# Block attention: normalising P on GpSimd, low halves of weights on VectorE

**Profile.** How to read it: one execution, slowest core, us unless ns; L and a number is a source line. 1 busy time by engine, 2 the same in 40 slices (tenths; PEclk the granted TensorE clock), 3 DMA queues, 4 the chain that set the end, 5 groups by cost and what they waited for, 6 DMA issues and landing times. The chain is left out here.

```text
span 481.6 us, 7380 instructions; the slowest of 8 cores (474.6 to 481.6 us)
## 1 busy us (share of the span) xinstructions
PE 389.1 (81%) x2496; PEld 328.5 (68%) x2496; DVE 291.3 (60%) x688; ACT 238.0 (49%) x547; POOL 164.8 (34%) x108
## 2 busy tenths in 40 slices
PE   0799999767487789896199996678799968989995
PEld 0688989656375666665177884566687748989993
DVE  2465655634746778782556675798877635942422
ACT  2277775413656576963023443867455433463510
POOL 1255672001334243333003221395300000778750
PEclk9999999997778998998689999779899997899998
DMA  7910000008700000000610000690000009764001
GB/s 217 296 32 1 1 1 0 1 0 262 264 1 1 2 1 0 3 1 1 147 49 1 1 2 0 181 307 19 1 1 2 0 13 271 270 204 162 1 0 44
DMA packets 25060, 33.29 MB, mean 69 GB/s; under 512 B 4672, under 2 KB 15168, under 8 KB 24896
## 3 DMA queue, kind: packets, MB, share of 16 engines
q1 hardware_dynamic: 25024, 32.83, 22.6%
HBM read 32.30 MB, written 0.52 MB: 68 GB/s over the span
## 5 line engine op out<-in xcount | busy, mean ns | idle before, releaser
L757 DVE CUSTOM_DVE_ANT_0 at_Pr<-at_S_bank,all_mask 128x128 f32<-128x128 f32 (+3 forms) x64 | 30.7, 488 | 28.9 <-PE at_S_bank L609 28.7
L1477 POOL TENSOR_TENSOR ew_Wd_l<-ew_Wd_in,ew_Wd_h 128x1024 fp32r<-128x1024 f32 x8 | 19.9, 2487 | 69.0 <-ACT ew_Wd_h L1467 69.0
L886 POOL TENSOR_TENSOR bw_W_l<-bw_W_in,bw_W_h 128x1024 fp32r<-128x1024 f32 x12 | 28.5, 2374 | 41.6 <-DVE bw_W_h L882 41.6
L699 ACT ACTIVATE at_Pr<-at_Pr,at_least 128x128 f32<-128x128 f32 (+3 forms) x64 | 36.0, 562 | 8.8 <-DVE at_least L757 8.4
L1472 POOL TENSOR_TENSOR ew_W_l<-ew_W_in,ew_W_h 128x2048 fp32r<-128x2048 f32 x7 | 32.4, 4624 | 13.7 <-ACT ew_W_h L1462 13.7
L165 POOL TENSOR_TENSOR tok_E_l<-all_H,tok_E_h 128x512 fp32r<-128x512 f32 x16 | 21.3, 1333 | 45.2 <-ACT tok_E_h L325 24.6
L1346 ACT ACTIVATE ba_Pr<-ba_Pr,ba_least 128x256 f32<-128x256 f32 (+1 forms) x32 | 19.7, 617 | 26.6 <-DVE ba_least L1382 26.4
L615 PE MATMUL at_T_bank<-all_ident,at_Pr 128*128 128x128 f32 x160 | 29.5, 286 | 1.9 <-ACT at_Pr L699 1.2
L1388 DVE TENSOR_SCALAR ba_Pr<-ba_Pr,ba_rden 128x256 f32<-128x256 f32 (+1 forms) x32 | 28.9, 904 | 0.0
L70 PE MATMUL bp_bank<-bw_W_h,bp_XT_l 128*128 128x512 f32 x64 | 26.4, 413 | 0.6 <-DVE bp_XT_l L1147 0.6
L1304 PE MATMUL ba_T_bank<-all_ident,ba_Pr 128*128 128x128 f32 x96 | 17.2, 290 | 11.7 <-DVE ba_PT_l L1392 11.4
(11 more groups left out here) (269 smaller groups left out, 1360.1 us busy)
## 6 DMA issues: line engine op xcount, KB each, us to landing
bw_W_in<-in_blk_w SPq DMA_DIRECT2D x6, 1024.0 KB, 15.0
bw_W_in<-in_blk_wo SPq DMA_DIRECT2D x8, 512.0 KB, 10.0
ew_W_in<-in_wg SPq DMA_DIRECT2D x8, 512.0 KB, 7.2
ew_W_in<-in_wu SPq DMA_DIRECT2D x8, 512.0 KB, 8.5
ew_Wd_in<-in_wd SPq DMA_DIRECT2D x8, 512.0 KB, 8.3
tok_W_in<-in_tok_w SPq DMA_DIRECT2D x1, 1536.0 KB, 13.4
aw_W_in<-in_attn_w SPq DMA_DIRECT2D x1, 1280.0 KB, 17.9
bp_norm<-in_blk_norm SPq DMA_DIRECT2D x1, 1280.0 KB, 8.4
```

Of the source, the lines that this page charges most:

```text
L699: act.activation(Pr[s % NP][:, 0:n], Pr[s % NP][:, 0:n], ACT.Exp, bias=least[:, one], scale=-1.0, accum_out=den[:, j % 2, h:h + 1])\
L757: dve.tensor_tensor_reduce(out=Pr[s % NP][:, 0:n], in0=S_bank[s % 2][:, 0:n], in1=mask[:, SEQ - n:SEQ], scale=-SCALE, scalar=-MASKED, op0= ...
L886: pool.tensor_tensor(self.piece(self.W_l, i), self.piece(self.W_in, i), self.piece(self.W_h, i).bitcast(F32), ALU.subtract).then_inc(self. ...
```

**Starting point.**

| what | before |
| --- | --- |
| time, median of 3 runs | 483.13 us (483.13 to 484.29) |
| profiled execution: its own time, span | 483.46 us, 481.6 us |
| spans of the eight cores | 474.6 to 481.6 us |
| busy: PE, DVE, ACT, POOL | 389.1, 291.3, 238.0, 164.8 us |
| block attention in the span | from about 303 to 394 us |

**Task.**

```python
scores = jnp.einsum('bhqd,bhkd->bhqk', q, k) / np.sqrt(DH)       # 16 heads, DH = 128, 512 positions
scores = jnp.where(causal, scores, jnp.finfo(jnp.float32).min)
attn = jax.nn.softmax(scores.astype(jnp.float32), axis=-1).astype(q.dtype)
o = jnp.einsum('bhqk,bhkd->bhqd', attn, v)
o = o.transpose(0, 2, 1, 3).reshape(B, S, H * DH) @ wo
x1 = res + o
h2 = rmsnorm(x1, ln2_w)
logits = t.astype(jnp.float32) @ router_w                        # t = h2
gate = jnp.einsum('td,edi->tei', t, wg)                          # then up (wu), silu, down (wd), 8 experts
```

**Patch.** GpSimd's part of the stage is now the normalisation of P, unit after unit, as one two-step operation (times the reciprocal, times 1.0). VectorE's slot loses it. VectorE gets the low halves of the output weights (one piece in each of slots 5 to 12, behind its other work of the slot), the router's two halves in slot 15, the first expert's gate and up weights in slot 16 and its down weights in slot 18. The helpers `split_router` and `lower_down` only get their parameter renamed, since another engine calls them.

```diff
--- before.py
+++ after.py
@@ -1280,13 +1280,10 @@
 
         @block.gpsimd
         def _(pool):
-            for i in range(WO):
-                w = bass.ts(i, WH)
-                pool.wait_ge(w_hi, i + 1)
-                pool.tensor_tensor(own.Wo_l[:, w], own.Wo_in[:, w], own.Wo_h[:, w].bitcast(F32), ALU.subtract).then_inc(w_lo, 1)
-            ew.split_router(pool)
-            ew.lower(pool, 0)
-            ew.lower_down(pool, 0)
+            for w in range(U):
+                n, one = keys(w), slice(w % NP, w % NP + 1)
+                pool.wait_ge(rden_ok, w + 1)
+                pool.tensor_scalar(Pr[w % NP][:, 0:n], Pr[w % NP][:, 0:n], rden[:, one], 1.0, ALU.mult, ALU.mult).then_inc(p_norm, 1)
 
         @block.tensor
         def _(pe):
@@ -1381,11 +1378,6 @@
                     dve.wait_ge(pt_done, max(s - NP + 1, 0))
                     dve.tensor_tensor_reduce(out=Pr[s % NP][:, 0:n], in0=S_bank[s % 2][:, 0:n], in1=masks.tables[s // HQ][:], scale=-SCALE,
                                              scalar=-MASKED, op0=ALU.add, op1=ALU.min, accum_out=least[:, s % NP:s % NP + 1]).then_inc(s_masked, 1)
-                if 0 <= s - 2 < U:
-                    w = s - 2
-                    n, one = keys(w), slice(w % NP, w % NP + 1)
-                    dve.wait_ge(rden_ok, w + 1)
-                    dve.tensor_scalar(Pr[w % NP][:, 0:n], Pr[w % NP][:, 0:n], rden[:, one], None, ALU.mult).then_inc(p_norm, 1)
                 if 0 <= s - LOWER < U:
                     w = s - LOWER
                     dve.wait_ge(pt_hi, w + 1)
@@ -1398,6 +1390,17 @@
                 if (f := pair_at(s)) is not None:
                     dve.wait_ge(o_hi, f + 1)
                     dve.tensor_tensor(O_l[f % PAIRS][:], O_bank[f % PAIRS][:, 0:PAIR * P], O_h[f % PAIRS][:].bitcast(F32), ALU.subtract).then_inc(o_lo, 1)
+                if 0 <= s - FIRST_PART - 1 < WO:
+                    i = s - FIRST_PART - 1
+                    w = bass.ts(i, WH)
+                    dve.wait_ge(w_hi, i + 1)
+                    dve.tensor_tensor(own.Wo_l[:, w], own.Wo_in[:, w], own.Wo_h[:, w].bitcast(F32), ALU.subtract).then_inc(w_lo, 1)
+                if s == EXPERT + 1:
+                    ew.split_router(dve)
+                if s == EXPERT + 2:
+                    ew.lower(dve, 0)
+                if s == EXPERT + 4:
+                    ew.lower_down(dve, 0)
                 if s >= OUT and (s - OUT) % HQ == HQ - 1:
                     t = (s - OUT) // HQ
                     dve.wait_ge(wo_done, (t + 1) * HQ)
...
```

More of the change, by code:

```diff
@@ L1440, in load_tables, with split_router @@
             sp.dma_start(to[:], dram).then_inc(self.tabs_in, 16)
[L1442 to L1447, removed]
+    def split_router(self, dve):
+        dve.wait_ge(self.tabs_in, 64)
+        dve.tensor_copy(self.Wr_h[:], self.Wr[:]).then_inc(self.wr_hi, 1)
+        dve.wait_ge(self.wr_hi, 1)
+        dve.tensor_tensor(self.Wr_l[:], self.Wr[:], self.Wr_h[:].bitcast(F32), ALU.subtract).then_inc(self.wr_lo, 1)
     def load(self, sp, e):
@@ L1472, in lower, with lower_down @@
         engine.tensor_tensor(lo[:], raw[:], hi[:].bitcast(F32), ALU.subtract).then_inc(self.lo, 1)
-    def lower_down(self, pool, e):
+    def lower_down(self, engine, e):
         raw, hi, lo = self.Wd[e % self.NW]
-        pool.wait_ge(self.down_hi, e + 1)
-        pool.tensor_tensor(lo[:], raw[:], hi[:].bitcast(F32), ALU.subtract).then_inc(self.down_lo, 1)
+        engine.wait_ge(self.down_hi, e + 1)
+        engine.tensor_tensor(lo[:], raw[:], hi[:].bitcast(F32), ALU.subtract).then_inc(self.down_lo, 1)
     def split(self, dve, e):
```

**After the run.** New time over old: 0.9892, so faster.

The changed kernel took 478.19 and 479.05 us in its two undisturbed executions, against a median of 483.35 us over the four executions of the kernel before: a ratio of 0.9892, 95% interval 0.9859 to 0.9924, or 5.2 us less. (In two further executions the cores of one die ran at a lower clock, at 510 us; they are left out here.)

What follows compares the result with a forecast made beforehand. The kernel's end was taken to follow the block attention one for one, bound by TensorE from 343 us and slowed earlier by VectorE's hold-up. Saving 4 us plus 2 us gave 483.1 - 6 = 477 us, range 472.5 to 481.8.

Steps and rivals of the forecast that it cites:

- VectorE is held up by GpSimd, and ending that brings the gain: Block attention's first half: GpSimd's subtractions stretch VectorE's sixteen normalisations to 21.2 us where 5.5 would do, about 15.7 us held up.
- The net 8.6 us of my sum, 21.2 less 12.6: First half: VectorE loses 21.2 us of normalisations and gains 12.6 us of subtractions; not all 8.6 us was expected to arrive.
- from 343 us on TensorE bounds the stage; little is to be had there: Block attention from 343 us on: TensorE, busy 34.48 of 35 us, is the bound, so little can be gained.
- 4 us from slots 5 to 12: Block attention, slots 5 to 12: 4 us less, from 3.0 us a slot before to some 2.5 after.
- My 3.0 us a slot before: Slots 5 to 12: the length of each slot before the change, read from the timeline, 3.0 us.
- The 2.5 us after: Slots 5 to 12: the expected length of each slot after the change, some 2.5 us.
- 2 us around the first expert's low halves: Where the first expert's low halves held VectorE's normalisation for 3937 ns: 2 us less.
- GpSimd's speed: GpSimd's normalisation would take near the 610 ns of its 128x512 copy, fit a slot, and be needed two slots later.

**Why the prediction was right in sum and wrong in its parts.**

**The sum.** Forecast: 477 us, by 6 us less. Measured: 478.2 and 479.1 us, by 5.2 us less (ratio 0.989). The whole gain lies in the block attention, whose length fell from 90.4 to 85.2 us (medians of the cores), and it reached the end one for one, as forecast; the experts' stage behind it kept its 87 us. That the sum came so near is luck: the 6 us were all looked for in two groups of slots that gave 2.3 us, and nearly half of the gain came from slots where none was forecast.

**The main cause** is that the normalisation of P left VectorE's queue. Four placements were measured, by who normalises and who makes the low halves of the weights: VectorE and GpSimd (the kernel before) 1, VectorE and VectorE 1.000, GpSimd and GpSimd 0.987, GpSimd and VectorE (the change) 0.989 of the time before, each against the kernel before on its own chip. Where the low halves are made changed nothing that the times can tell; where P is normalised is worth 1.1 to 1.3%. This is shown by the runs. How the gain spreads over the stage is not the same for both: with the low halves on GpSimd as well, slots 5 to 19 took 32.2 us against 34.9 after the change and 37.2 before, and what follows 47.7 us against 46.1 and 48.6.

**The step "VectorE is held up by GpSimd, and ending that brings the gain"** failed. The hold-up was real: a normalisation took 1325 ns beside GpSimd's subtractions and 347 ns once GpSimd was idle. But with the subtractions and the normalisation both on VectorE the hold-up was gone and the kernel took as long as before, as 13.2 us of subtractions filled the 15.7 us of waiting. The net 8.6 us of my sum, 21.2 less 12.6, mixed two things: 3 us from trading the hold-up for subtractions, a trade that brought nothing, and 5.5 us of normalisation itself, which had to leave the queue for the gain. What the hold-up alone costs, with the subtractions made by nobody, was not tried.

**The step "from 343 us on TensorE bounds the stage; little is to be had there"** failed, and it was the costliest misreading: 2.5 of the 5.2 us came from there (slots 19 to 31 from 31.2 to 29.4 us, the rest from 17.4 to 16.7). TensorE's busy share, 34.48 of 35 us, counts matrix instructions by modelled ends that overlap their successors. In the trace every second turn of P started 0.44 to 0.56 us behind the product ahead of it, where 0.23 us is the pace of neighbouring products; it waited for the low half of the earlier tile, which stood in VectorE's queue behind a normalisation of 0.48 us. With the normalisation away, a pair of slots fell from 5.34 to 5.10 us, 1.3 us over slots 22 to 31. Behind slot 31 two more such turns started 1.14 and 0.57 us behind before the change and 0.74 and 0.24 after, another 0.7 us. The last 0.4 us, in slots 19 to 22, was not traced. Putting the normalisation behind the low half, still on VectorE, gave only 5.28, because the turn needs both.

**The term "4 us from slots 5 to 12"** was mis-sized: 1.3 us, 21.9 to 20.6. My 3.0 us a slot before was read on the slowest core over slots 6 to 12 alone; over 5 to 13 it was 2.74, and 2.36 on three cores of eight (18.9 us), which the change made slower here. The 2.5 us after was nearly right (2.57), but the reason was not named: in every second slot VectorE waits 0.8 us for ScalarE's high half of O and only then subtracts for 1.2 us, with the next masking behind it. With the subtraction put ahead of that wait, these slots fell to 16.9 us and the kernel to 0.983 of the time before.

**The term "2 us around the first expert's low halves"** was mis-sized too: 1.0 us (slots 16 to 19 from 10.6 to 9.6). VectorE's own 2.3 us subtraction blocks the masking behind it much as the hold-up did: the slot took 5.06 us, and 5.19 before. Most of the 1.0 us goes with TensorE's granted clock, which the sum did not count: before the change slots 16 to 19 took 10.7 to 10.8 us on four cores at 0.89 over slots 13 to 19, 10.0 us on a core of the same pattern at 1.00, and 9.6 us after it on seven cores at 1.00. Whether the change raised the clock, or it came with the shorter stage, was not tested.

**GpSimd's speed** was estimated well, 692 ns for 512 columns against 610 ns of a copy, and it was mostly off the critical path. The Trainium skill, "Perfetto Trace Analysis", section "Optimizing Scalar/DVE Operations", warns that offloading between GpSimd and VectorE might not help since they share a port. Here it did: the kernel took 0.989 of the time. The port made some of GpSimd's normalisations longer, up to 1.38 us, and TensorE seldom waited for them: twice on the slowest core, 2.9 us in all.

**What to carry to other kernels.**

A busy share near 100% for TensorE doesn't say that it is the bound: compare the starts of neighbouring matrix instructions, and where one lags at a fixed place of each round, look at what stands in the releasing engine's queue ahead of the operation that it waits for. When a change moves work both ways between two engines, time each direction alone: here moving the normalisation made the gain and moving the subtractions none, and the best place found for the subtractions was ahead of a wait in the same queue. Where two engines hold each other up, ask which of them has slack, rather than how long the held operation is.

**What the runs showed of the hardware.**

- The hold-up goes both ways: GpSimd's 128x256 normalisation took 0.48 us alone and 1.37 to 1.38 us beside VectorE's subtraction of two SBUF tiles (1.21 us), which itself stayed at 1213 ns (1212 beside an idle GpSimd). VectorE's 128x256 subtractions with one input in PSUM took 0.41 us in the kernel before, much of it beside GpSimd's subtractions, and 0.42 beside an idle GpSimd.
- One multiplication of a 128x512 tile took GpSimd 692 ns and VectorE 482 ns, a ratio of 1.4; a subtraction of two 128x1024 tiles took 2408 and 1213 ns, a ratio of 2.0.
- Cores of one kernel ran the same slots at different speeds. Before the change slots 5 to 13 took 21.9 us on cores 0, 1, 4 and 6 at a mean granted clock of 0.84, the same 21.9 us on core 2 at 0.92, and 18.9 us on cores 3, 5 and 7 at 0.91. After the change all eight cores took 20.4 to 21.0 us. So the clock doesn't tell the two patterns apart; what does, the traces don't show.
- The granted clock is a mean of two levels, 1.00 (2.4 GHz) and 0.50 (1.2 GHz). In slot 16 of the kernel before TensorE was busy 2.45 of 5.20 us on cores 1 and 2 alike; in slots 17 and 18 the mean clock then was 0.60 and 0.77 on core 1, and the two slots took 5.55 us, but 1.00 on core 2, where they took 4.77 us.
